# Three waits of ScalarE for quarters of z, set one tile apart from the start of a recurrence

## The chip, the cores and the metric

One core of a Trainium2 chip runs the whole program. The metric is the device time of one execution in microseconds, as a median over runs. The engines are TensorE (PE; its weight loads are PEld), VectorE (DVE), ScalarE (ACT), GpSimd (POOL) and SyncE (SP). Each works through its own program in order, and they wait for each other on semaphores. A DMA adds 16 to its semaphore when it has landed.

## The reference

x has 32 rows of 64 steps of 256 numbers; cond has 32 rows of 256. What is computed, cut to what matters:

```python
# layer 0: gated recurrence over 64 steps, then a mixture of 8 experts with top 2
gate = sigmoid(h @ Wh.T + z_t @ Wz.T + b)          # z = x, h0 = cond
h    = tanh(h * (1 - alpha) + gate * z_t)
gate_hidden = einsum('nh,erh->ner', hs, W_A)       # score = its norm per expert
out0 = sum over the top 2 of w * (W_down @ (silu(W_B @ gate_hidden) * (W_up @ h)))
x1 = x + out0
# layer 1: plain recurrence over 64 steps, then a quantised FFN
h  = tanh(x1_t @ Wx + b + h @ Wh)
out = x1 + bitlinear(gelu(bitlinear(hs, w1)), w2)
```

## The kernel before, in words

The 2048 tokens (64 steps of 32 rows) are 16 tiles of 128 tokens, each of 4 steps. The stages follow each other: recurrence 0 with the products for the gates beside it, routing (ranks, slots, indices), 39 expert tiles that are gathered by index, and recurrence 1 with the FFN beside it. Products are made of float16 halves: z_hi and z_lo, h_hi and h_lo.

z lies in SBUF with features on partitions and comes in five transfers, all issued by SyncE: tile 0 (semaphore s_zfirst), tiles 1 to 3 (s_z[0]), and three quarters of four tiles each, tiles 4 to 7 (s_z[1]), 8 to 11 (s_z[2]) and 12 to 15 (s_z[3]). The last three stand behind wa (0.5 MB) and wb (two transfers of 1 MB) in SyncE's program, and ahead of the weights of the second recurrence.

GpSimd splits z tile by tile (`split_z`, L383 and L392), and waits for s_z[q] itself ahead of the first tile of quarter q. Ahead of tile 2 it splits wa and issues the load of wup. Later it splits wb, wup and wdn, then issues the loads of w1, w2 and x_tm (L437 to L441), and does not wait for the recurrence until s_at in the routing.

One step n of recurrence 0, in the tile function `gate_tile` that each engine has:

- TensorE: `recur` adds the products with the previous h to bank 0 or 1 (L758 with h_hi, L765 with h_lo) and gives pre_ready. Behind it come z_project for the next tile (steps 2 and 3), the transposes (L780) and the gate products (L791) of the tile before.
- ScalarE: the sigmoid L574; after VectorE's scan, the tanh twice, L576 (h_hi) and L577. At step 1 of a tile it copies the z of the next tile into terms (`copy_z`, L588). It also does `gates_high` (L560) and `square` (L567) for the tile two before.
- VectorE: the scan L1125, h_lo (L1134), h times leak (L1137), and beside them gates_low (L1156), sums of squares (L1162) and copy_rows (L1151).
- SyncE: stores each tile's rows (L335) and gate rows (L339). `gates_high(t)` waits for the gate store of tile t - 2, as its buffer is reused.

ScalarE's program for the recurrence begins with copy_z(0) and a wait for s_z[0], then gate tiles 0, 1 and 2, a wait for s_z[1], gate tile 3, and waits for s_z[2] and s_z[3] ahead of the loop over the others. copy_z(4) in gate tile 3 is the first reader of quarter s_z[1] on ScalarE, copy_z(8) in gate tile 7 that of s_z[2], copy_z(12) in gate tile 11 that of s_z[3]. copy_z is the only thing on ScalarE that reads z.

At the end of the recurrence stand the gates of the last two tiles and the squares of them, then the routing on VectorE (L1185 on), which all later stages need.

Of the kernel before, what the change touches and what calls it, by code (L numbers as in the profile page):

```python
# [31 lines left out]
def live(t, count=TILES):  # L32

    return not isinstance(t, int) or 0 <= t < count
# [7 lines left out]
def adaln_ffn(nc, x_fm, x_tm, h0_fm, w0, biases, alpha, wa, wb, wup, wdn, w1c, w1, w2, out):  # L42
# [17 lines left out]
    with ctx:  # L60
# [3 lines left out]
        def sem(name):  # L64
            return ctx.enter_context(nc.semaphore(name))
# [128 lines left out]
        def fm(b, n=KT):  # L194
            return bank[b][:, 0:n * P].rearrange("p (k t) -> p k t", k=n)
# [11 lines left out]
        s_z = [sem(f"s_z{i}") for i in range(4)]  # L207
# [337 lines left out]
        def _(sc):  # L545
# [10 lines left out]
            def gates_high(t, par):  # L556
                sc.wait_ge(gate_mm, t + 1)
                if live(t - 2):
                    sc.wait_ge(ga_st[par], 8 * (t - par))
                sc.activation(ga_s[par][:, :, 0, :], bank[4 + par][:, :].rearrange("p (e r) -> p e r", e=E), ACT.Copy  # L560
                              ).then_inc(ga_hi_r, 1)

            def square(t, par, half):
                if live(t - 1) and squares_of(t) is sq:
                    sc.wait_ge(score_done, 2 * t - 1 + half)
                cols = slice(half * 256, (half + 1) * 256)
                sc.activation(squares_of(t)[:, cols], bank[4 + par][:, cols], ACT.Square).then_inc(sq_done, 1)  # L567

            def gate_tile(k, par):
                for s in range(SPT):  # L570
                    n = SPT * k + s
                    cols = slice(s * BATCH, (s + 1) * BATCH)
                    sc.wait_ge(pre_ready, n + 1)
                    sc.activation(gate[:, :, :, 1], fm(par)[:, :, cols], ACT.Sigmoid).then_inc(gate_ready, 1)  # L574
                    sc.wait_ge(v_ready, n + 1)
                    sc.activation(h_hi[par][:, :, cols], v[:, :, :, 1], ACT.Tanh).then_inc(hi_ready, 1)  # L576
                    sc.activation(hg[:, :, :], v[:, :, :, 1], ACT.Tanh).then_inc(h_ready, 1)  # L577
                    if live(k - 2) and s == 0:
                        gates_high(k - 2, par)
                    if live(k - 2) and s >= 2:  # L580
                        if s == 2:
                            sc.wait_ge(ga_lo_r, 2 * (k - 2) + 2)
                        square(k - 2, par, s - 2)
                    if live(k + 1) and s == 1:
                        copy_z(k + 1, 1 - par)

            def copy_z(t, par):
                sc.activation(terms[:, par, :, :, :, 0], z[:, :, bass.ds(t * P, P)].rearrange("p k (s b) -> p s k b", s=SPT),  # L588
                              ACT.Copy).then_inc(z_ready, 1)
# [1 line left out]
            sc.wait_ge(s_zfirst, 16)  # L591
            copy_z(0, 0)
            sc.wait_ge(s_z[0], 16)
            gate_tile(0, 0)
            gate_tile(1, 1)
            gate_tile(2, 0)
            sc.wait_ge(s_z[1], 16)
            gate_tile(3, 1)
            sc.wait_ge(s_z[2], 16)
            sc.wait_ge(s_z[3], 16)  # L600
            with sc.Fori(2, (TILES - 2) // 2) as i:
                gate_tile(2 * i, 0)
                gate_tile(2 * i + 1, 1)
# [860 lines left out]
```

## Time and profile before

| | |
|---|---|
| median of 3 runs | 432.14 us (430.85 to 432.56) |
| the profiled execution's own time | 432.14 us |
| its span | 430.4 us |
| busy: PE, DVE, POOL, ACT | 344.8, 261.1, 248.2, 212.5 us |

The span is the time from the first to the last instruction of the profiled execution; its own time is 1.7 us more. "Busy" is the time in which an engine had an instruction at work. In the rows below an instruction is named by its line in the program (L574), its output and its inputs. The clock column gives the share of full TensorE clock that was granted: 1.00 is 2.4 GHz and 0.50 is 1.2 GHz. A chain of waits goes back from the last instruction to what released each one, and is printed in order of time.

### The profile page before, as it was taken

How to read it: one execution, taken by the hardware profiler on the slowest of the kernel's cores; microseconds unless marked ns; L12 is line 12 of the kernel's file. 1: busy time of each engine (PE TensorE's matmuls, PEld its weight loads, DVE VectorE, ACT ScalarE, POOL GpSimd, SP SyncE). 2: the span in 40 equal slices, each digit the busy share in tenths (PEclk: the TensorE clock that was granted, in tenths of full speed). 3: DMA queues.
4: the chain of work that ended last, by engine and by line, in shares of the span. 5: the costliest groups of instructions: out<-in, count | busy, mean ns of one | idle time of the engine just before them, and what ended most of it. 6: DMA issues, size and time to landing. Idle time of an engine off the chain costs nothing.

```text
span 430.4 us, 12276 instructions
## 1 busy us (share of the span) xinstructions
PE 344.8 (80%) x3791; PEld 233.5 (54%) x3792; DVE 261.1 (61%) x758; ACT 212.5 (49%) x664; POOL 248.2 (58%) x274
## 2 busy tenths in 40 slices
PE   2887778887610489999999999999728999999972
PEld 1544445444300156666666666666417777777741
DVE  5467767677599376834433433433335888989781
ACT  2355555555440144454454454454404787788781
POOL 3579999999004566765555555551066677775221
PEclk9999998899855579999999999999955899999997
DMA  8981455715910122232222232232122122221011
GB/s 209 255 324 50 160 180 220 269 65 163 346 62 2 32 66 65 74 90 58 80 82 58 79 82 58 79 76 57 38 63 62 50 63 78 73 62 49 26 38 37
DMA packets 22525, 42.81 MB, mean 99 GB/s; under 512 B 3986, under 2 KB 14610, under 8 KB 21604
## 3 DMA queue, kind: packets, MB, share of 16 engines
q0 software_dynamic: 6560, 23.17, 18.0%
q1 hardware_dynamic: 15664, 19.31, 14.0%
q8 instruction: 15, 0.25, 0.2%
q14 instruction: 10, 0.08, 0.1%
q10 hardware_dynamic: 276, 0.01, 0.0%
HBM read 28.97 MB, written 13.50 MB: 99 GB/s over the span
## 4 chain that ended last, share of the span: by engine, by line
PE 57%; DVE 17%; ACT 8%; DMA 6%; issue 6%; POOL 2%; DVEq 0%; POOLq 0%; SPq 0%; ACTq 0%
PE bank L919 14%; PE bank L895 12%; PE bank L758 6%; DVE bank L1125 5%; PE bank L765 5%; PE bank L905 4%; PE bank L885 4%; ACT h_hi L576 3%; ACT bank L574 2%; DMA z_lo<-y_rows,idx 2%; DMA gate_rows<-ga_s 2%; PE bank L871 2%; PE bank L745 2%; PE bank L1023 2%; DVE wrec L1334 2%
## 5 line engine op out<-in xcount | busy, mean ns | idle before, releaser
L1268 DVE TENSOR_TENSOR wrec<-bank,wrec 128x512 f16<-128x512 f32 x39 | 27.0, 692 | 80.7 <-ACT wrec L639 80.3
L895 PE MATMUL bank<-wup_s,xt 128*128 x234 | 65.2, 389 | 1.0 <-issue 1.0
L919 PE MATMUL bank<-wdn_s,wrec 128*128 x468 | 62.6, 278 | 3.0 <-ACT wrec L639 1.0
L758 PE MATMUL bank<-h_hi,wrec_hi 128*128 128x32 f16 x512 | 44.0, 182 | 21.9 <-ACT h_hi L576 20.8
L758 PEld LDWEIGHTS bank<-h_hi,wrec_hi 128*128 128x128 f16 x512 | 34.9, 98 | 48.5 <-ACT h_hi L576 43.4
L478 POOL DMA_INDIRECT xs<-hs_rows,idx x39 | 41.5, 1064 | 31.6 <-POOL idx L474 31.6
L919 PEld LDWEIGHTS bank<-wdn_s,wrec 128*128 128x128 f16 x468 | 41.9, 96 | 17.3 <-issue 7.0
L633 ACT ACTIVATE z_lo<-bank 128x256 f32<-128x256 f32 x39 | 15.0, 384 | 61.6 <-PE bank L919 61.6
L481 POOL DMA_INDIRECT gs<-gate_rows,idx x39 | 38.2, 980 | 11.9 <-issue 11.3
L504 POOL DMA_INDIRECT z_lo<-y_rows,idx x32 | 32.4, 1011 | 18.1 <-POOL idx L499 12.2
L758 PE MATMUL bank<-h_hi,wrec_lo 128*128 128x32 f16 x512 | 42.3, 178 | 0.0
L1125 DVE TENSOR_TENSOR_SCAN bank<-bank,terms 128x128 f32<-128x128 f32 x64 | 27.6, 432 | 21.7 <-ACT bank L574 18.0
L765 PE MATMUL bank<-h_lo,wrec_hi 128*128 128x32 f16 x512 | 33.8, 181 | 5.9 <-DVE h_lo L1392 5.3
L895 PEld LDWEIGHTS bank<-wup_s,xt 128*128 128x128 f16 x234 | 23.2, 99 | 20.9 <-issue 3.3
L758 PEld LDWEIGHTS bank<-h_hi,wrec_lo 128*128 128x128 f16 x512 | 33.1, 99 | 2.3 <-issue 0.3
L639 ACT ACTIVATE wrec<-bank 128x512 f16<-128x512 f32 x39 | 23.3, 597 | 19.5 <-PE bank L905 19.5
L519 POOL TENSOR_SCALAR z<-z_hi,quant 128x1024 f16<-128x1024 f32 x16 | 18.2, 1140 | 22.2 <-DVE quant L1375 21.5
L576 ACT ACTIVATE h_hi<-bank 128x64 f16<-128x64 f32 x64 | 14.3, 224 | 32.2 <-DVE bank L1125 32.2
L765 PEld LDWEIGHTS bank<-h_lo,wrec_hi 128*128 128x128 f16 x512 | 21.8, 98 | 13.1 <-DVE h_lo L1392 6.8
L704 ACT ACTIVATE h_hi<-bank 128x64 f16<-128x64 f32 x64 | 14.7, 230 | 24.7 <-PE bank L765 24.5
L1279 DVE TENSOR_TENSOR terms<-terms,bank 128x512 f32<-128x512 f32 x39 | 26.4, 677 | 0.5 <-ACT terms L647 0.5
L1392 DVE TENSOR_TENSOR h_lo<-h,h_hi 128x64 f16<-128x64 f32 x64 | 18.6, 291 | 13.0 <-ACT h L705 12.1
(206 smaller groups left out, 926.0 us busy)
## 6 DMA issues: line engine op xcount, KB each, us to landing
y_rows<-z_lo SPq DMA_DIRECT2D x39, 128.0 KB, 1.9
stage<-wup POOLq DMA_DIRECT2D x2, 2048.0 KB, 10.7
gate_rows<-ga_s SPq DMA_DIRECT2D x16, 256.0 KB, 2.6
stage<-wdn POOLq DMA_DIRECT2D x2, 2048.0 KB, 9.3
stage<-wb SPq DMA_DIRECT2D x2, 1024.0 KB, 13.7
hs_rows<-hs_out SPq DMA_DIRECT2D x16, 128.0 KB, 2.6
stage<-w POOLq DMA_DIRECT2D x2, 1024.0 KB, 8.2
stage<-x_tm POOLq DMA_DIRECT2D x1, 2048.0 KB, 16.1
```

Source lines behind the costliest of these rows:

```text
L478: pool.indirect_dma_start(out=xs[par][:, :], out_offset=None, in_=hs_dram, in_offset=bass.IndirectOffsetOnAxis(ap=idx[par][:, 0:1], axis=0 ...
L481: pool.indirect_dma_start(out=gs[par][:, :], out_offset=None, in_=ga_dram, in_offset=bass.IndirectOffsetOnAxis(ap=idx[par][:, 1:2], axis=0 ...
L504: pool.indirect_dma_start(out=dst[:, :], out_offset=None, in_=y_dram, in_offset=bass.IndirectOffsetOnAxis(ap=idx[par][:, c:c + 1], axis=0) ...
L576: sc.activation(h_hi[par][:, :, cols], v[:, :, :, 1], ACT.Tanh).then_inc(hi_ready, 1)
L639: sc.activation(act_t[:, 0, :, :].rearrange("p k t -> p (k t)"), bank[(7, 3)[par]][:, :], ACT.Copy).then_inc(at_hi_r, 1)
L758: mm(fm(par)[:, ft, cols], w[:, m, kt, fcols], h_hi[pp][:, kt, pcols], start=False, stop=True, skip_group_check=True)
L765: ins = mm(fm(par)[:, ft, cols], wrec_hi[:, m, kt, fcols], h_lo[pp][:, kt, pcols], start=False, stop=True, skip_group_check=True)
L895: ins = mm(bank[4 + par][:, :], xt[par][:, b, kt, :], w_slice(wup_s, a, kt, e), start=kt == 0 and n == 0, stop=kt == KT - 1 and n == 2)
L919: ins = mm(bank[6][:, 0:D], act_t[:, a, ft, :], w_slice(wdn_s, b, ft, e), start=n == 0, stop=n == len(todo) - 1)
L1125: ve.tensor_tensor_scan(flat(v[:, :, :, :]), flat(gate[:, :, :, :]), flat(terms[:, par, s]), 0.0, ALU.mult, ALU.add).then_inc(v_ready, 1)
L1268: ve.tensor_tensor(act_t[:, 1, :, :].rearrange("p k t -> p (k t)"), bank[(7, 3)[par]][:, :], act_t[:, 0, :, :].rearrange("p k t -> p (k t) ...
L1279: ve.tensor_tensor(act[:, :], silu[:, :], bank[4 + par][:, :], ALU.mult).then_inc(act_r, 1)
```

## The change

ScalarE's waits for s_z[1], s_z[2] and s_z[3] are set behind gate tiles 0, 1 and 2. Before, the wait for s_z[1] stood behind gate tile 2 and the other two behind gate tile 3. The rest of the program is the same.

```diff
             sc.wait_ge(s_zfirst, 16)
             copy_z(0, 0)
             sc.wait_ge(s_z[0], 16)
-            gate_tile(0, 0)
-            gate_tile(1, 1)
-            gate_tile(2, 0)
-            sc.wait_ge(s_z[1], 16)
+            for c in range(1, 4):
+                gate_tile(c - 1, (c - 1) % 2)
+                sc.wait_ge(s_z[c], 16)
             gate_tile(3, 1)
-            sc.wait_ge(s_z[2], 16)
-            sc.wait_ge(s_z[3], 16)
             with sc.Fori(2, (TILES - 2) // 2) as i:
                 gate_tile(2 * i, 0)
                 gate_tile(2 * i + 1, 1)
```

## Rows read from the trace of the kernel before

**Rows 1.** The page's part 4, shares of the chain by engine.

```profile
PE 57%; DVE 17%; ACT 8%; DMA 6%; issue 6%; POOL 2%; DVEq 0%; POOLq 0%; SPq 0%; ACTq 0%
```

**Rows 2.** Chain of waits, 14 to 24 us: start us, us, engine, output and line.

```profile
16.74 0.22 ACT bank L574
16.98 0.44 DVE bank L1125
```

**Rows 3.** ScalarE's timeline: start us, us, engine, line, operation, tiles, [idle before].

```profile
15.88 0.22 ACT L577 ACTIVATE bank<-bank 128x64 f32<-128x64 f32 x1
16.74 0.21 ACT L574 ACTIVATE bank<-bank 128x64 f32<-128x64 f32 x1 [0.64 <-PE bank L765]
...
23.49 0.21 ACT L574 ACTIVATE bank<-bank 128x64 f32<-128x64 f32 x1 [0.61 <-PE bank L765]
...
30.20 0.21 ACT L574 ACTIVATE bank<-bank 128x64 f32<-128x64 f32 x1 [0.38 <-PE bank L765]
...
36.84 0.21 ACT L574 ACTIVATE bank<-bank 128x64 f32<-128x64 f32 x1 [0.31 <-PE bank L765]
```

**Rows 4.** SyncE's timeline: the issue of the three later quarters of z.

```profile
5.15 2.33 SPq L317 DMA_DIRECT2D z<-x_fm  x3
```

**Rows 5.** Landing of z issues: of the first two quarters, then of the last two.

```profile
DMA to landing us min/median/max: 17.5/19.9/22.4
...
DMA to landing us min/median/max: 22.4/22.6/22.8
```

**Rows 6.** GpSimd's timeline: issue of wup, and the first split of each later quarter.

```profile
15.10 0.78 POOL L387 DMA_DIRECT2D stage<-wup  x1 [0.67 <-POOL wa_s L412]
...
22.71 0.41 POOL L383 TENSOR_SCALAR z_hi<-z 128x256 f16<-128x256 f32 x1 [4.49 <-DMA z<-x_fm]
...
28.28 0.41 POOL L383 TENSOR_SCALAR z_hi<-z 128x256 f16<-128x256 f32 x1 [1.03 <-DMA z<-x_fm]
...
32.79 0.41 POOL L383 TENSOR_SCALAR z_hi<-z 128x256 f16<-128x256 f32 x1
```

**Rows 7.** TensorE's timeline: gate products in tiles 1 and 2 and at the end.

```profile
18.23 1.44 PE L791 MATMUL bank<-wa_s,h_hi 128*128 128x512 f16 x3
...
24.96 0.81 PE L791 MATMUL bank<-wa_s,h_hi 128*128 128x512 f16 x3
...
118.58 1.06 PE L791 MATMUL bank<-wa_s,h_lo 128*128 128x512 f16 x2
```

**Rows 8.** GpSimd's timeline: the first of the last loads, and its last work.

```profile
100.48 0.76 POOL L437 DMA_DIRECT2D stage<-w  x1 [0.60 <-POOL wdn_s L412]
...
107.45 1.15 POOL L412 TENSOR_TENSOR wrec_lo<-wrec,wrec_hi 128x512 f16<-128x512 f32 x1
```

**Rows 9.** DMA issues: the gate stores of 102.16 and 115.58, us to landing last.

```profile
gate_rows<-ga_s SPq DMA_DIRECT2D x1, 256.0 KB, 9.4
...
gate_rows<-ga_s SPq DMA_DIRECT2D x1, 256.0 KB, 3.7
```

**Rows 10.** Chain of waits, 100 to 160 us: the gate store, and the routing's first product.

```profile
108.82 8.65 DMA gate_rows<-ga_s
...
131.68 1.53 DVE z L1229 x2
```

**Rows 11.** ScalarE's timeline at the end of the recurrence.

```profile
111.61 0.60 ACT L560 ACTIVATE ga_s<-bank 128x512 f16<-128x512 f32 x1 [0.23 <-DMA gate_rows<-ga_s]
112.11 0.22 ACT L574 ACTIVATE bank<-bank 128x64 f32<-128x64 f32 x1
...
117.56 0.60 ACT L560 ACTIVATE ga_s<-bank 128x512 f16<-128x512 f32 x1 [0.74 <-DMA gate_rows<-ga_s]
...
119.91 0.67 ACT L567 ACTIVATE terms<-bank 128x256 f32<-128x256 f32 x2
```

**Rows 12.** Windows: length, busy of PE, PEld, DVE, ACT, POOL, clock, DMA share, GB/s.

```profile
145.30:155.40 10.10, 7.70 (x29) 3.48 (x30) 3.49 (x5) 1.92 (x5) 6.33 (x9) 0.50 0.17 49
315.00:337.00 22.00, 15.09 (x205) 11.86 (x205) 10.73 (x35) 6.98 (x27) 14.60 (x22) 0.51 0.26 73
```

## The prediction, on record before the run

> **What bounds the kernel now.** I read the page's chain of waits first, to see that no engine is the bound throughout: TensorE has 57% of the chain, VectorE 17%, ScalarE 8% [rows 1]. So the price of a moved wait has to be read in its own stage. That stage is the first recurrence (64 steps in 16 tiles of 4). Its piece of the chain goes round in a ring: ScalarE's sigmoid L574, VectorE's scan L1125, ScalarE's tanh L576, TensorE's L758 and L765, and the next sigmoid at 16.74, whose scan follows it at 16.98 [rows 2]. Whatever holds ScalarE holds the ring; there is no second chain beside it to fill the time.
>
> Next, ScalarE's timeline gives the clock of the tiles: the first sigmoids of tiles 1 to 4 start at 16.74, 23.49, 30.20 and 36.84, and the last tanh of tile 0 starts at 15.88 and ends at 16.10 [rows 3]. Then the transfers. SyncE issues the three later quarters of z at 5.15 to 7.5 us [rows 4], behind 2 MB of wb among others. One issue takes 0.78 us on average, so they leave at about 5.2, 5.9 and 6.7. The first, second and third land 17.5, 22.4 and 22.8 us after issue [rows 5]. GpSimd, which waits for the same semaphores, shows the landings by itself: it stands idle for 4.49 us and starts on quarter 1 at 22.71, and on quarter 2 at 28.28; on quarter 3 it starts at 32.79 with no wait [rows 6], and by issue and time to landing (6.7 + 22.8) that one lands at 29.5. ScalarE's waits in the kernel before stand ahead of the sigmoids at 30.20 (s_z[1]) and 36.84 (s_z[2], s_z[3]): the data are there by then, and they cost nothing.
>
> **The change part by part.** No instruction is added or removed that computes or moves data; the three waits go to the ends of tiles 0, 1 and 2.
>
> *s_z[1] after tile 0.* ScalarE comes to it at 16.1 and the quarter lands at 22.7. Behind it on ScalarE's queue stand the sigmoid of step 4 and everything after. Its input has been ready since 16.74 as before, so the sigmoid starts at about 22.71 instead: 22.71 - 16.74 = 5.97 us. Who waits for it: VectorE's scan of step 4, through it TensorE's step 5, and VectorE's copy_rows(0), on which SyncE's first store hangs; SyncE has no load queued behind that store. GpSimd waits for nobody in this ring until s_at, which VectorE gives with the work at 131.68 us [rows 10]. None of the data in quarter 1 is used before tile 3 (copy_z(4)), so nothing is gained by the wait. Nothing covers it: the recurrence's next steps need each other. The trace has this landing once; I allow 0.7 us either way (4% of 17.5), so 5.3 to 6.7.
>
> *s_z[2] after tile 1.* Tile 1 began 5.97 later, so ScalarE needs its next sigmoid at 23.49 + 5.97 = 29.46, and quarter 2 lands at 28.28: 1.2 us to spare, cost 0. If the landing slips by over 1.2 us the rest is added; I give it 0 to 0.8 (rival C).
>
> *s_z[3] after tile 2.* Needed at 30.20 + 5.97 = 36.17, landed at 29.5: cost 0, cover 6.7 us.
>
> *TensorE after the pause.* It has the rest of step 4, the transposes and one gate matmul to do, to about 17.5, and then stands idle until tanh of step 4, near 23.7. In tile 1 of before its three 128x512 matmuls of L791 took 1.44 us (1.2 GHz), in tile 2 0.81 us (2.4 GHz) [rows 7]. Tile 1 took 23.49 - 16.74 = 6.75, tile 3, at the high clock, took 36.84 - 30.20 = 6.64. One more tile at the low clock costs 0.11; I take that, from 0 to the 1.5 of rival B.
>
> *What the delay gives back at the end of the recurrence.* GpSimd issues 4 MB of loads (w1, w2, x_tm) from 100.48 us on, on its own time, not moved by the change [rows 8]. The gate store issued at 102.16 then takes 9.4 us to land and the one at 108.82 takes 8.65 [rows 9, 10]; ScalarE waits for these two 0.23 and 0.74 us [rows 11]. The second wait is in the chain. Shifted by 5.97, that store leaves at 114.8, and by then the load is near its end: the store of 115.58 needed 3.7 us [rows 9]. It lands near 118.5, and is wanted at 117.56 - 0.74 + 5.97 = 122.8. So the 0.74 goes. What is late next is TensorE: its six gate matmuls of the last tile end at 118.58 + 1.06 = 119.64 [rows 7], 0.27 before the squares at 119.91 that need them [rows 11]. At the low clock that it has there only 0.23 is won, at the full one 0.72. The other wait (0.23, ahead of the sigmoid at 112.11) I expect to stay: one tile of 6.65 us before the store of 102.16 there is one too, which moves from 95.5 to 101.5, right into the head of the same load. Given back: 0.1 to 0.84, I take 0.4, about the middle, as the clock's level there is open.
>
> *Everything after it* hangs on the chain routing, gathers, experts, and moves as a whole. GpSimd is idle from 108.6 [rows 8] to 131.7 [rows 10], so its weight preparation neither covers nor prolongs it.
>
> The sum: 5.97 + 0 + 0 + 0.11 - 0.4 = 5.7 us. The profiled execution's own time is 432.14 (span 430.4 and 1.7 around it) and is also the median of the three runs, so 432.14 + 5.7 = **437.8 us**, 1.3% slower. Where the clock's rises fall in the later stages is a scatter that the kernel before has too: its three runs lie between 1.3 below and 0.4 above the median.
>
> **The rivals.**
> A, the forecast: one wait of 6 us and little else.
>
> B, the pause leaves TensorE at the low clock for the rest of the recurrence. For it: the clock was low in tile 1, after an equally thin start. Against it: the kernel before was at 2.4 GHz in tile 2 after one tile of the same work [rows 7]. Price: 14 tiles x 0.11 = 1.5 in place of 0.11, so 439.2. The Trainium skill, in "TensorE: Matmul & The Clock Gate", section "Loop structure matters more than you think", warns of just this pattern, a DMA wait ahead of the matmuls that sends the array back to the low rate; no row of before has such a pause in the recurrence. By that rule, coming back with every tile, the sum is B's.
>
> C, quarter 2 stops ScalarE as well, because GpSimd's 2 MB of wup, issued at 15.1, shares the engines with it more strongly than it did. 2 us later than before it would be 0.8 past the spare 1.2, so 0.8 more, 438.6. Against it: nothing ahead of it on either queue is changed, and the first hs_rows store now comes later than it.
>
> D, no change: the delay is hidden by something that the later stages wait for anyway, or quarter 1 is in fact there at 16 us. For it: GpSimd's loads and 4 MB that land at 118. Against it: their first reader stands in VectorE's program behind the work at 131.68 [rows 10], and the chain passes through none of them; GpSimd's 4.49 us of idle time show the quarter absent. Time 432.1.
>
> E, faster: the shift puts the routing and the two later stages on other phases of the clock. TensorE is at 0.50 from 145.3 to 155.4 with 7.70 us busy, and at 0.51 from 315 to 337 with 15.1 us busy [rows 12]. If it were at the full clock in both, the busy time would halve, at best 3.8 + 7.5 = 11.3 us, giving 432.1 + 5.7 - 11.3 = 426.5. It decides from 5.7 us on, half of that bound. Against it: both lows follow stretches in which TensorE has almost nothing to do, and the change leaves these stretches alone.
>
> **How the numbers follow.** A 0.80, B 0.06, C 0.06, D 0.05, E 0.03. The likeliest is A: 437.8. A's own range is 437.8 - 0.7 (landing) - 0.4 (tail) - 0.9 (scatter, less than the full 1.3 as these will not all fall together) = 435.8, and above 437.8 + 0.7 + 0.3 + 0.4 = 439.2. Up to 439.6 it takes in B and C. Less than 0.5% (2.2 us) can't be told from no change here. Slower by more than that: A, B and C with a little off for chance, 0.92; within it 0.05; faster 0.03.
>
> **What would show it.** In the changed kernel ScalarE's timeline should have a gap from about 16.1 to 22.7 ended by the z load, and the first sigmoids of tiles 1, 2 and 3 at 22.7, 29.5 and 36.2 with no DMA wait ahead of the last two. TensorE should idle some 6 us from 17.5. The gates_high that starts at 117.56 should start near 122.8, and the wait for a gate store ahead of it should be gone, and the routing should start 5 to 6 us later. The prediction is wrong if quarter 1 lands before 20 us, if a second DMA wait appears at tile 2, or if the stretch from the end of the recurrence to the end of the span changes its length by more than 2 us.

## The result, and the profile after

The changed kernel takes 438.44 us (median of 6 runs, 436.7 to 440.9), the kernel before, run beside it, 431.39 (6 runs, 430.85 to 432.56). The ratio is 1.0175, 95% interval 1.015 to 1.020: 1.75% or 7.05 us slower, where 1.3% or 5.7 us was forecast. The runs after lie 4.2 us apart, those before 1.7. With those taken beside later kernels, the record has 20 executions of the changed kernel, from 436.7 to 441.3 us with a median of 439.15, so 7.05 lies toward the low end of what it costs.

First ScalarE's timeline of the kernel after; it answers to [rows 3] and [rows 11].

```profile
15.50 0.22 ACT L577 ACTIVATE bank<-bank 128x64 f32<-128x64 f32 x1
23.32 0.21 ACT L574 ACTIVATE bank<-bank 128x64 f32<-128x64 f32 x1 [7.60 <-DMA z<-x_fm]
...
30.19 0.21 ACT L574 ACTIVATE bank<-bank 128x64 f32<-128x64 f32 x1 [0.73 <-PE bank L762]
...
36.90 0.21 ACT L574 ACTIVATE bank<-bank 128x64 f32<-128x64 f32 x1 [0.38 <-PE bank L762]
...
118.19 0.60 ACT L560 ACTIVATE ga_s<-bank 128x512 f16<-128x512 f32 x1 [0.26 <-DMA gate_rows<-ga_s]
...
122.02 0.21 ACT L574 ACTIVATE bank<-bank 128x64 f32<-128x64 f32 x1 [0.32 <-PE bank L762]
...
123.25 0.59 ACT L560 ACTIVATE ga_s<-bank 128x512 f16<-128x512 f32 x1
...
126.22 0.66 ACT L567 ACTIVATE terms<-bank 128x256 f32<-128x256 f32 x2 [0.51 <-PE bank L788]
```

The first sigmoid of tile 1 has a new reason to be idle, the load of z, for 7.60 us. Those of tiles 2 and 3 wait for TensorE as before: the other two moved waits cost nothing. In this execution the tile would have begun at 14.67 + 1.68 = 16.35 (its start-up was 0.39 us quicker than that of [rows 3]), so the pause is 23.32 - 16.35 = 6.97 us.

GpSimd's timeline, as in [rows 6], shows the same landings by an engine that the change does not touch.

```profile
23.37 0.41 POOL L383 TENSOR_SCALAR z_hi<-z 128x256 f16<-128x256 f32 x1 [5.68 <-DMA z<-x_fm]
...
28.62 0.41 POOL L383 TENSOR_SCALAR z_hi<-z 128x256 f16<-128x256 f32 x1 [0.71 <-DMA z<-x_fm]
```

And the chain of waits of 14 to 30 us, where [rows 2] had the ring alone: the load now stands in it, from its issue on.

```profile
5.13 18.16 DMA z<-x_fm
23.29 0.02 issue
23.32 0.22 ACT bank L574
```

TensorE's timeline shows its idle time at the pause, and its gate products in tile 1 and at the end, as in [rows 7]. The change has three lines less, so L791 of before is L788 here.

```profile
24.30 0.21 PE L755 MATMUL bank<-h_hi,wrec_hi 128*128 128x32 f16 x1 [7.12 <-ACT h_hi L576]
...
24.80 1.44 PE L788 MATMUL bank<-wa_s,h_hi 128*128 128x512 f16 x3
...
31.66 0.81 PE L788 MATMUL bank<-wa_s,h_hi 128*128 128x512 f16 x3
...
125.13 1.06 PE L788 MATMUL bank<-wa_s,h_lo 128*128 128x512 f16 x2
```

The milestones of the two profiled executions, from their timelines:

| start of | before | after | later by |
|---|---|---|---|
| first sigmoid of tile 1 | 16.74 | 23.32 | 6.58 |
| first sigmoid of tile 3 | 30.20 | 36.90 | 6.70 |
| last sigmoid | 115.47 | 122.02 | 6.55 |
| gates_high of tile 14 | 117.56 | 123.25 | 5.69 |
| squares of the last tile | 119.91 | 126.22 | 6.31 |
| slot comparison in the routing (L1233, L1230 after) | 133.12 | 139.33 | 6.21 |
| last store of an expert tile | 310.7 | 316.7 | 6.0 |
| end of the span | 430.4 | 435.6 | 5.2 |

The loss is there at the first tile and stays. Of the 6.0 us at the last store of an expert tile 5.2 are left at the end: the last stage, from that store on, took 118.9 us after and 119.7 before. TensorE's clock differs there too. The windows view of the kernel after, over the stretches that answer to [rows 12] (6 us later), has 0.71 and 0.61 where [rows 12] has 0.50 and 0.51:

```profile
151.20:161.30 10.10, 7.11 (x35) 3.47 (x35) 3.54 (x5) 2.39 (x7) 6.33 (x9) 0.71 0.18 49
321.00:343.00 22.00, 15.34 (x224) 12.18 (x224) 11.10 (x37) 7.90 (x31) 15.02 (x22) 0.61 0.26 73
```

This does not explain the 0.8 us. In the profiles of two kernels of the experiments below, act_delay5 and z1_tile1, the 22 us that answer to the second of these stretches are at 0.61 as well, and the last stage takes 119.9 and 119.7 us; act_delay10 has 0.57 and takes 118.3. What sets the length of the last stage stays open.

### The profile page after: what moved, and what is told of

Its sections match the earlier page's. It is cut to its first block, busy times and chain, and to the rows that moved or that the text cites. A ratio compares the mean times of both kernels' runs of the same rounds, so it can differ in the third digit from the quotient of the medians.

```text
span 435.6 us, 12277 instructions
## 1 busy us (share of the span) xinstructions
PE 341.4 (78%) x3791; PEld 230.8 (53%) x3792; DVE 260.2 (60%) x758; ACT 212.5 (49%) x664; POOL 247.7 (57%) x274
## 4 chain that ended last, share of the span: by engine, by line
PE 53%; DVE 16%; DMA 10%; ACT 7%; issue 7%; POOL 2%; SPq 1%; DVEq 0%; POOLq 0%; ACTq 0%
PE bank L916 14%; PE bank L892 12%; DVE bank L1122 5%; PE bank L755 5%; PE bank L762 4%; DMA z<-x_fm 4%; PE bank L882 4%; PE bank L902 4%; DMA z_lo<-y_rows,idx 3%; ACT h_hi L576 2%; ACT bank L574 2%; DMA gate_rows<-ga_s 2%; PE bank L868 2%; PE bank L1020 2%; DVE wrec L1331 1%
## 5 line engine op out<-in xcount | busy, mean ns | idle before, releaser
L519 POOL TENSOR_SCALAR z<-z_hi,quant 128x1024 f16<-128x1024 f32 x16 | 18.3, 1142 | 22.2 <-DVE quant L1372 21.4
L574 ACT ACTIVATE bank<-bank 128x64 f32<-128x64 f32 x64 | 13.3, 208 | 29.2 <-PE bank L762 20.3
```

## The experiments

Theory 1: the loss is one pause, the landing of quarter 1 minus the time at which tile 1 would begin, and nothing but its length counts. The rivals: the other two waits carry a part; a wait for a DMA costs otherwise than a pause; TensorE's low clock after the pause carries a part; the loss comes from a later stage. Each group of kernels was run beside the kernel before.

| kernel | median us | before | ratio (95%) | pause in the profile, us |
|---|---|---|---|---|
| changed kernel | 438.44 | 431.39 | 1.0175 (1.015 to 1.020) | 6.97 |
| z1_only | 439.41 | 432.03 | 1.0171 (1.014 to 1.020) | 9.15 |
| z23_only | 435.83 | 432.03 | 1.0096 (1.007 to 1.012) | 4.32 |
| after_z_early | 431.62 | 432.03 | 0.9992 (0.997 to 1.001) | 0 |
| before_z_early | 431.50 | 432.03 | 0.9996 (0.998 to 1.001) | 0 |
| act_delay10 | 436.68 | 431.67 | 1.0115 (1.010 to 1.013) | 5.86 |
| act_delay5 | 434.15 | 431.67 | 1.0058 (1.003 to 1.008) | 2.55 |
| z1_tile1 | 432.56 | 431.67 | 1.0008 (0.999 to 1.003) | 1.72 |
| after_fill | 442.08 | 431.67 | 1.0246 (1.023 to 1.027) | 7.95 |
| after_again | 438.85 | 431.55 | 1.0160 (1.013 to 1.019) | 7.43 |
| after_fill10 | 440.76 | 431.55 | 1.0208 (1.018 to 1.024) | 7.3 |
| loads_late | 430.64 | 431.55 | 0.9976 (0.996 to 0.999) | 0 |
| best | 431.36 | 431.55 | 0.9996 (0.998 to 1.002) | 0 |

The pause is the start of the sigmoid behind the wait or the added work, less that of the sigmoid ahead of it plus one step (1.66 to 1.69 us).

**z1_only.** One wait moved, two left.

```diff
             gate_tile(0, 0)
+            sc.wait_ge(s_z[1], 16)
             gate_tile(1, 1)
             gate_tile(2, 0)
-            sc.wait_ge(s_z[1], 16)
             gate_tile(3, 1)
```

> Only the wait for s_z[1] moves behind gate tile 0; s_z[2] and s_z[3] stay behind gate tile 3. Theory 1 (the first moved wait is the whole cost): as slow as the changed kernel, 6 to 7.5 us over the kernel before, and ScalarE idle for some 7 us after tile 0. Theory 2 (the waits for the second and third later quarter carry a part): clearly less than the changed kernel, by 1 us or more.

Measured: 7.4 us slower, ratio 1.0171 against 1.0175. The first moved wait is the whole loss. Its profiled execution met a late landing (ScalarE's timeline):

```profile
25.48 0.21 ACT L574 ACTIVATE bank<-bank 128x64 f32<-128x64 f32 x1 [9.78 <-DMA z<-x_fm]
```

**z23_only.** The wait for s_z[2] behind tile 1, those for s_z[1] and s_z[3] behind tile 2.

```diff
             gate_tile(0, 0)
             gate_tile(1, 1)
+            sc.wait_ge(s_z[2], 16)
             gate_tile(2, 0)
             sc.wait_ge(s_z[1], 16)
+            sc.wait_ge(s_z[3], 16)
             gate_tile(3, 1)
-            sc.wait_ge(s_z[2], 16)
-            sc.wait_ge(s_z[3], 16)
```

> The wait for s_z[2] goes behind gate tile 1 and that for s_z[3] behind gate tile 2, where s_z[1] stays. Without the first pause tile 2 wants to begin at 23.5 us, and quarter 2 lands at 28.3 to 28.6. Theory 1 (a wait costs the landing minus the time the tile would begin): 28.5 - 23.5 = 5 us pause, the kernel 4 to 5.5 us slower than before, though this same wait costs nothing in the changed kernel; after that pause tile 3 begins at about 35 and s_z[3] costs nothing. Theory 2 (these waits are free in any order): within 0.5 us of before.

Measured: 3.8 us slower, a little under the 4 to 5.5 expected, and one pause, at tile 2:

```profile
27.39 0.21 ACT L574 ACTIVATE bank<-bank 128x64 f32<-128x64 f32 x1 [4.93 <-DMA z<-x_fm]
```

The landing was at 27.4 in this execution, which makes the pause 27.39 - 23.07 = 4.32. So the second wait is free in the changed kernel only because the first one has already pushed tile 2 past the landing. The prices of such waits do not add up; the latest landing against the time wanted decides.

**after_z_early and before_z_early.** The changed kernel and the kernel before, with another order of loads on SyncE.

```diff
-            for n in range(2):
-                for dst, src in staged[n]:
-                    sp.dma_start(dst, src).then_inc(s_stage[n], 16)
+            for dst, src in staged[0]:
+                sp.dma_start(dst, src).then_inc(s_stage[0], 16)
             for c in range(1, 4):
                 load_z(c * zq, (c + 1) * zq, s_z[c])
+            for dst, src in staged[1]:
+                sp.dma_start(dst, src).then_inc(s_stage[1], 16)
```

> The changed kernel, with SyncE issuing the three later quarters of z ahead of the two 1 MB transfers of wb instead of behind them. Half as many bytes (2.0 of 4.1 MB) are ahead of quarter 1, so it should land near 12 to 14 us, before ScalarE asks at 15.5. Theory 1 (the cost is the lateness of the data): the whole loss goes, at most 1 us over before or even under it, and no DMA wait ahead of the first sigmoid of tile 1. Theory 2 (the position of the waits in the program costs in itself, or the loads are bound by something other than what stands ahead of them): still 3 us or more slower.

> The kernel before with the same new order of SyncE's loads. It is the reference for the run with the changed waits: theory 1 puts both within 0.5 us of each other. GpSimd loses its 4.5 and 1 us of idle time before the later splits, so its last loads start up to 5 us earlier (95 to 96 instead of 100.5) and end before the last gate stores: the 0.7 us wait ahead of gates_high at the end of the recurrence should go, which gives 0.2 to 1 us faster than before. If GpSimd instead waits for wb later, no gain.

Measured: 431.62 and 431.50, 0.1 us apart. With the data early, the three waits cost nothing where they stand, and the whole 7 us are gone. Of the three issues of after_z_early, the view of z's transfers says (count, first and last start, then the time to landing):

```profile
L317 SPq DMA_DIRECT2D z<-x_fm x3: 469/469/967, 3.9 to 4.9; - x3
...
DMA to landing us min/median/max: 6.6/7.4/9.1
```

where [rows 5] has 17.5, 22.4 and 22.8. The last of them is there by 4.9 + 9.1 = 14.0 us, before the first moved wait. The gain that I also expected of before_z_early did not come (431.50 against 432.03, interval 0.998 to 1.001). The waits ahead of gates_high did go, as expected: GpSimd issues its last loads from 92.92 us on, and neither gates_high at 112.48 nor that at 117.73 waits for a store. But one thing was overlooked: wa is there sooner, so GpSimd splits it from 9.27 us on instead of 11.18, in the time in which VectorE prepares the first step. From the first sigmoid to the second it takes 2.35 us (2.48 in after_z_early) instead of 1.79. That is taken up under best.

**act_delay10 and act_delay5.** The kernel before with its waits in place, and n = 10 or 5 chained copies between tiles 0 and 1.

```diff
             gate_tile(0, 0)
+            for i in range(n):
+                sc.activation(sq[:, :].rearrange("p (k t) -> p k t", k=KT), z[:, :, 0:256], ACT.Copy).then_inc(s_pad, 1)
+                sc.wait_ge(s_pad, i + 1)
             gate_tile(1, 1)
```

> The kernel before, with ten chained copies of 128x512 put on ScalarE between gate tiles 0 and 1; the three waits stay where they were. Each takes some 0.65 us with its wait, 6.5 in all, so the first sigmoid of tile 1 should start about 6 us late without any DMA wait. Theory 1 (only the length of the pause counts): 5 to 6.5 us slower than before, with the scatter of the kernel before, since the pause does not hang on a landing. Theory 2 (waiting for the DMA costs beyond its length, for instance in the DMA queues): 1 us or more less than the length of the pause gives.

> The same with five copies, some 3.3 us of work and 2.7 of pause. Theory 1, price linear in the pause: 2 to 3.2 us slower than before, half of the run with ten. Theory 2 (a step, as from the TensorE clock falling in the longer pause only, or a fixed give-back of 1 us at the end of the recurrence): the two runs are not in the ratio of their pauses, this one under 1.5 or over 4.

Measured: 5.0 us for a pause of 5.86, and 2.5 us for one of 2.55. ScalarE's timeline of act_delay10:

```profile
15.66 6.54 ACT L597 ACTIVATE sq<-z 128x512 f32<-128x512 f32 x10
22.23 0.21 ACT L575 ACTIVATE bank<-bank 128x64 f32<-128x64 f32 x1
...
117.60 0.60 ACT L561 ACTIVATE ga_s<-bank 128x512 f16<-128x512 f32 x1 [0.76 <-DMA gate_rows<-ga_s]
```

A pause with no DMA in it costs about its length, so it is the stop of the ring that counts, not what it waits for. The price is close to linear, with 0.9 us less than the pause in the longer one.

**z1_tile1.** The wait for s_z[1] behind tile 1.

```diff
             gate_tile(0, 0)
             gate_tile(1, 1)
+            sc.wait_ge(s_z[1], 16)
             gate_tile(2, 0)
-            sc.wait_ge(s_z[1], 16)
```

> Only the wait for s_z[1] moves, to behind gate tile 1: one tile earlier than before, one later than in the changed kernel. ScalarE wants tile 2 at about 23.1 us. Quarter 1 landed at 21.4, 22.7, 23.3 and 25.5 us in the four profiled executions so far. Theory 1 (price is landing minus wanted, never below nothing): 0 to 2.4 us by execution, on the median 0 to 0.8 over before, with more scatter upward than before. Theory 2 (the landing follows the pause, that is, it is late because the engines stand still): a landing at 22.7 or earlier each time, and no change.

Measured: ratio 1.0008 (0.999 to 1.003), medians 0.9 us apart. It can't be told from no change. The profiled execution met a landing at 24.70 and a pause of 1.72; its landing was thus not tied to a stop of the engines, as ScalarE and TensorE worked on until 23. Theory 2 of the expectation (landing by 22.7 each time) is out. That a stop adds nothing to the landing is not shown by this one execution.

**after_fill, after_fill10 and after_again.** The changed kernel with 30 or 10 added matmuls in TensorE's pause, and the changed kernel once more.

```diff
                         gates_of(k - 1, 1 - par, (0, 1, 4, 5)[s], (1, 4, 5, 6)[s])
+                    if isinstance(k, int) and k == 1 and s == 0:
+                        for _ in range(30):
+                            mm(bank[5][:, 0:D], wrec_hi[:, 0, 0, 0:P], wrec_hi[:, 1, 0, :],
+                               start=True, stop=True, skip_group_check=True)
```

> The changed kernel with 30 extra matmuls of 128x256 into an unused bank on TensorE behind its first gate product of tile 1, so that TensorE works through most of ScalarE's pause (about 17 to 23 us); their output is not used. Theory 1 (the clock is worth little in the recurrence): within 0.5 us of the changed kernel, the time from first sigmoid of tile 1 to that of tile 2 near 6.65 instead of 6.87 us. Theory 2 (the cold TensorE after the pause carries a part of the loss): 1 us or more faster than the changed kernel.

> The changed kernel with 10 extra matmuls behind TensorE's first gate product of tile 1 instead of 30 (their output is not used). The run with 30 was 10.4 us over before, 3 more than the changed kernel, and the cause is open. If work in the pause costs by itself, through the clock or the memory ports: about a third of these 3 us. If it is where the clock's lows fall in the last stages of one program or another: anything from 0 to 3, not in the ratio of the matmuls.

> The changed kernel once more, beside the others of this call. Theory 1 (the loss is the landing of quarter 1 minus the 16.3 us at which ScalarE wants tile 1, and the landing itself scatters): 5 to 9 us over before, and in the profiled execution the pause ends at the landing, wherever between 21.4 and 25.5 us that is. Theory 2 (the loss is fixed and the scatter comes from later stages): the same 7 us while the pause differs.

Measured: after_fill 10.4 us over before, after_fill10 9.2, after_again 7.3. Neither theory of after_fill expected it slower. TensorE's timeline of after_fill:

```profile
16.97 4.72 PE L808 MATMUL bank<-wrec_hi 128*128 128x256 f16 x30
25.77 0.85 PE L788 MATMUL bank<-wa_s,h_hi 128*128 128x512 f16 x3
28.37 0.63 PE L788 MATMUL bank<-wa_s,h_lo 128*128 128x512 f16 x1
```

The added work brought TensorE to the high clock for the first gate products after the pause (0.85 us for three where the changed kernel needs 1.44), but the clock fell again: the clock column of the windows is low from 26 to 34 us, and single products of 128x512 take 0.63 us until 31.9. In the changed kernel the clock column reads 1.00 over the same stretch, but there too the durations show the low clock from 24.8 to 30.9 us (0.62 us for the product of 30.31, then 0.81 for three at 31.66). So at the start of these kernels the durations tell the clock, and the column alone does not. Tile 1 took 6.85 us as against 6.87. So the low clock after the pause is worth nothing that could be won this way. Ten matmuls did not even raise the clock: the three products behind the pause took 1.44 us in after_fill10.

The extra 2 to 3 us come later, mostly in the last stage: from the last store of an expert tile to the end it is 121.4 us in after_fill and 120.8 in after_fill10, against 118.9 in the changed kernel, 119.3 in after_again and 119.7 before. Another 0.6 to 1.0 us lies between the routing's comparison and that store (178.0 and 178.3 us, against 177.4 and 177.3 in the changed kernel). Three times the matmuls did not cost three times as much (1.9 us with 10, some 3 with 30). Why the last stage is longer in both stays open.

after_again repeats the loss with another landing: pause 7.43 in the profile, ended by the load at 24.41, and 7.3 us on the medians.

**loads_late.** The kernel before, with GpSimd's last loads later. The removed lines are those of L437 to L441, and they stand unchanged behind the new wait.

```diff
-            pool.dma_start(stage[0] ... w1 ...)
-            pool.dma_start(stage[0] ... w2 ...)
-            pool.dma_start(rows, x_tm ...)
...
             for m in (2, 3):
                 then_wait(split(wrec_hi[:, m], wrec_lo[:, m], wrec[:, m]))
+            pool.wait_ge(ga_st[1], 16 * (TILES // 2 - 1))
+            pool.dma_start(stage[0] ... w1 ...)
+            pool.dma_start(stage[0] ... w2 ...)
+            pool.dma_start(rows, x_tm ...)
```

> The kernel before, with GpSimd's 4 MB of last loads (w1, w2, x_tm) issued behind its split of the second recurrence's weights and a wait for the gate store of tile 13, instead of at 100.5 us. If those loads are what makes the gate stores slow (8.7 and 9.4 us against 2 to 3.7): both waits of ScalarE for a gate store go, 0.23 and 0.74, and the kernel is 0.2 to 0.8 us faster than before, which is the give-back that was forecast for the changed kernel. If the loads now collide with the last stores or the first gathers: slower by up to 2 us.

Measured: ratio 0.9976 (0.9964 to 0.9988), 0.9 us faster than before, over 12 runs. GpSimd's and ScalarE's timelines:

```profile
117.47 0.77 POOL L453 DMA_DIRECT2D stage<-w  x1 [12.14 <-DMA gate_rows<-ga_s]
```

```profile
110.77 0.59 ACT L561 ACTIVATE ga_s<-bank 128x512 f16<-128x512 f32 x1
...
116.02 0.60 ACT L561 ACTIVATE ga_s<-bank 128x512 f16<-128x512 f32 x1
```

Neither gates_high waits for a store any more, against 0.23 and 0.74 us in [rows 11]; the two gate stores of 101 to 108 us took 2.0 us to land instead of 9.4 and 8.65. So the collision of [rows 9, 10] was what the forecast took it for. This is the only version that beat both kernels, by 0.24% over the kernel before, which is less than the 0.5% under which the forecast called a difference no change; over 12 and 22 runs it is clear of 1.

**best.** loads_late and the early quarters of z together.

> The late loads together with SyncE's z quarters ahead of wb, and ScalarE's waits where they were before. If both give what theory 1 says: no DMA wait at either end of the recurrence, 0.2 to 1 us faster than before, and no better than the late loads alone, since the early quarters remove no wait from the chain. If not: no difference from before beyond 0.3 us.

Measured: 0.9996 (0.998 to 1.002), no better than before, so the early quarters took the gain away again. No gates_high waits for a store here either; the loss is at the start. VectorE's timeline, of the kernel before and then of best, shows where:

```profile
9.76 0.23 DVE L1114 TENSOR_TENSOR terms<-h,leak 128x64 f32<-128x64 f32 x1
```

```profile
9.35 1.12 DVE L1114 TENSOR_SCALAR leak<-leak,leak_in 128x32 f32<-128x32 f32 x2
10.50 2.07 DVE L1116 TENSOR_TENSOR terms<-h,leak 128x64 f32<-128x64 f32 x1
```

and GpSimd's, of the same kernel:

```profile
9.26 1.04 POOL L384 TENSOR_SCALAR wa_s<-stage 128x1024 f16<-128x1024 f32 x1
10.38 2.12 POOL L413 TENSOR_TENSOR wa_s<-stage,wa_s 128x1024 f16<-128x1024 f32 x1
```

The same product on VectorE took 0.23 us in the kernel before, where GpSimd was idle from 9.3 to 11.2 us. In best it ends at 12.57, when GpSimd's subtraction has ended at 12.50, and the second sigmoid of the recurrence starts 4.14 us after the first instead of 1.79. The size of this loss hangs on a tenth of a microsecond: in before_z_early the product starts at 9.38, ahead of the subtraction, and lasts 1.00 us, until GpSimd's copy has ended at 10.31; there the loss is 0.56 us. The profiled execution of best took 433.08 us, near the top of its 12 runs (429.9 to 433.5), so its 2.35 us is not the typical loss; that the two outcomes make the spread of these runs is likely but not shown.

## Why the prediction was right, and which term was off

*The mechanism and its place.* The forecast was one pause of ScalarE behind tile 0, ended by the landing of quarter 1. The profile shows just that, z1_only shows that this wait is all of it, after_z_early that it is the lateness of the data, and act_delay10 and act_delay5 that the ring's stop is paid at about its length.

*s_z[1]: the term that was mis-sized.* I put 5.97 us with 0.7 either way, from the single landing at 22.71. The programs are the same over the first 16 us in all kernels that load z in the order of before, so each profile gives one more landing. GpSimd's first split of quarter 1 started at 22.71 (before), 23.37 (after), 25.53, 21.40, 25.01, 23.77, 24.75, 24.36, 24.47, 23.65 and 23.73 us: a mean of 23.9 and a range of 21.4 to 25.5. The tile would begin at 16.3 to 16.4 in most of them (16.74 in the profile of before, 16.98 in after_again). So the typical pause is 23.9 - 16.4 = 7.5, not 5.97 (1.2 us of the difference is the landing, 0.3 that tile 1 of the profiled execution began later than in most), and it reaches from 5.0 to 9.1, not from 5.3 to 6.7. The 4% that I allowed came from no row. Part of this may be due to the stop itself: in the seven executions in which ScalarE stood still or copied behind tile 0 the landing was at 24.3 on average, in the four others at 23.1, with ranges that overlap (23.4 to 25.5 and 21.4 to 24.75), so eleven are too few to tell. Three executions suggest that a later landing is paid in full: with the first sigmoid of tile 1 at 23.32 (after), 24.41 (after_again) and 25.48 (z1_only) they took 437.36, 438.75 and 439.48 us. Whether this spread is all of why the changed kernel's runs lay further apart than those of before stays open: only the profiled executions show their landing, and in a later group 19 runs of the kernel before lay 3.2 us apart as well.

*s_z[2], s_z[3].* 0 forecast, 0 found. z23_only shows that this hung on the first pause, as the working had it (wanted at 29.46, landed at 28.28; in the profile after, 30.19 and 28.62).

*TensorE after the pause.* Forecast 0.11 for one tile at the low clock. Tile 1 took 30.19 - 23.32 = 6.87 against 6.75 before, tile 2 6.71 as before: 0.12 found. The place was a little off: the forecast had one more tile at the low clock, and what came was a longer low stretch within tile 1 (in the kernel before a product at 22.56 was already down to 0.44 us, here the one at 30.31 still took 0.62). Rival B (the clock stays low through the recurrence, 439.2) is out by its mechanism: the later tiles run at 6.64 to 6.71 us, no longer than before (6.64 to 6.80), and the gate products are back at 0.81 us for three by 31.7. That its time is near the measured one is chance; the missing part lay in the landing. The trace agrees with the warning of the Trainium skill that went with it, whose bad case has a DMA wait in every turn of the loop, for the one stop that there was: the low clock came right behind it and did not come back with each tile.

*The give-back.* Forecast 0.4, with 0.23 if TensorE's last gate products are at the low clock. The wait of 0.74 us for the gate store went as forecast, gates_high of tile 14 starting only 5.69 us later, and TensorE took its place: at the low clock (1.06 us for two, as before) it holds the squares by 0.51 us. What was left of the gain is 6.55 - 6.31 = 0.24. The other store wait stayed as forecast (0.26 us ahead of the sigmoid at 118.69, the one of 112.11 before), but not for the reason given. The forecast looked at the store that moves from 95.5 to 101.5. That one did slow down (issued at 102.09, 6.7 us instead of 2.0), but it landed at 108.8 and held nobody, as gates_high of tile 12 starts only at 111.21. The wait is for the same store as before, which moved from 102.16 to 108.72 and took 9.4 us again. Here the right answer was luck. The forecast had 0.23 for the low clock, which is what came, and 0.72 for the full one; 0.4 was a guess between them.

*Everything after.* It moved as a whole, but not to the last 1 us: from the routing's comparison to the end it is 296.3 us after and 297.3 before. In the profiled executions of the other kernels this stretch was between 296.1 and 297.5 (298.0 in loads_late, 299.1 and 299.4 in the two with added matmuls), with the waits in either place, so it is the scatter that the forecast had put at 0.9, not a gain.

*The sum.* 7.5 + 0.12 - 0.24 = 7.4, against 7.05 measured in the first comparison and 7.3 in after_again. By this sum, and by the 439.15 of the 20 executions, the typical loss is nearer to 7.5 us than to 7.05, so it is in part luck that the measured median lay as near to the 437.8 of the forecast as it did. C, D and E did not happen: no second wait, no cover, and no gain from the clock.

## What to carry to other kernels

A wait that costs nothing where it stands is free only because the data have landed by then; moving it ahead puts it against the landing, so look up the landing by another engine that waits for the same semaphore. On an engine that is part of a recurrence, the whole queue behind the wait stops, and the pause is paid at nearly its full length (5.0 us for 5.86 here, 2.5 for 2.55). Take the landing of a transfer that stands behind megabytes of others from several executions, not from one: here it moved by 4 us.

## What the runs showed of the hardware

The landing of a 512 KB load behind 3.5 MB of others scattered from 21.4 to 25.5 us over eleven profiled executions in which the loads were issued in the same order. With 2 MB fewer ahead of them, the three loads of this size landed 6.6 to 9.1 us after issue in after_z_early.

A product of 128x64 with two inputs in SBUF took 0.23 us on VectorE alone, and 1.00 to 2.07 us beside GpSimd's split of wa; each time it ended within 0.1 us of the end of the instruction that GpSimd had at work. The Trainium skill, "GPSIMD Engine Reference", section "8. Key points", says that GpSimd shares its SBUF interfaces with VectorE and contends with VectorE instructions that have two SBUF inputs. The trace agrees, with a factor of nine on a small instruction. The same product a step later, with one input in PSUM (the tile bank), took 0.21 us beside the same subtraction of GpSimd in loads_late. I had not counted this when I moved the loads of z, since GpSimd's idle time looked like pure waste.

Thirty matmuls put into a pause of TensorE raised its clock for the first products behind it (0.85 us for three instead of 1.44), but single ones then took 0.63 us until 31.9, and nothing was won.
